# A gated delta-rule mixer on one core: where the two delta spreads and the key normalisation stand among the decay steps

**Profiler page.** How to read it: one execution, slowest core, us unless ns; L and a number is a source line. 1 busy time by engine, 2 the same in 40 slices (tenths; PEclk the granted TensorE clock), 3 DMA queues, 4 the chain that set the end, 5 groups by cost and what they waited for, 6 DMA issues and landing times. The chain is left out here.

```text
span 2510.9 us, 52953 instructions
## 1 busy us (share of the span) xinstructions
PE 2270.2 (90%) x18501; PEld 2183.4 (87%) x18501; DVE 1882.2 (75%) x4934; ACT 1288.5 (51%) x3437; POOL 999.8 (40%) x1072
## 2 busy tenths in 40 slices
PE   3699999999999999999999999728999999999998
PEld 2599889898898898899898998718999999999997
DVE  2589989899999999999999998568645554554543
ACT  2445555555555555555555554225445555554543
POOL 2233343443443443443443433134444444444443
PEclk7799999999999999999999999858999999999999
DMA  1112222222222222222122221132223332333222
GB/s 58 26 37 44 41 52 46 41 52 45 42 52 41 45 51 44 44 52 44 42 52 43 44 47 40 29 108 70 39 42 77 83 75 45 77 54 65 45 43 28
DMA packets 346696, 125.57 MB, mean 50 GB/s; under 512 B 280944, under 2 KB 339776, under 8 KB 346304
## 3 DMA queue, kind: packets, MB, share of 16 engines
q1 hardware_dynamic: 321344, 88.48, 15.9%
q0 software_dynamic: 25088, 33.70, 8.3%
HBM read 54.69 MB, written 33.88 MB: 35 GB/s over the span
## 5 line engine op out<-in xcount | busy, mean ns | idle before, releaser
L1729 POOL DMA_INDIRECT out_dram<-ys,row_col x128 | 213.5, 1668 | 396.9 <-DVE ys L1429 377.4
L1033 PE MATMUL rec_banks<-ap,d_diag 128*128 128x96 f32 x2048 | 248.4, 281 | 75.9 <-DVE d_diag L760 75.9
L1033 PEld LDWEIGHTS rec_banks<-ap,d_diag 128*128 128x128 f32 x2048 | 240.0, 196 | 88.2 <-issue 88.1
L1597 PE MATMUL bank<-w_hi,act_hi 128*128 128x256 f32 x1024 | 288.3, 282 | 0.0
L1599 PE MATMUL bank<-w_hi,act_lo 128*128 128x256 f32 x1024 | 288.2, 281 | 0.0
L1598 PE MATMUL bank<-w_lo,act_hi 128*128 128x256 f32 x1024 | 288.2, 281 | 0.0
L1401 DVE TENSOR_TENSOR act_lo<-act_full,act_hi 128x512 fp32r<-128x512 f32 x256 | 174.0, 690 | 114.5 <-ACT act_hi L1529 112.5
L1073 PE MATMUL gram<-mk,k_diag 128*128 128x96 f32 (+2 forms) x2048 | 250.6, 283 | 1.2 <-DMA k_diag<-k_pair 1.2
L1073 PEld LDWEIGHTS gram<-mk,k_diag 128*128 128x128 f32 x2048 | 245.1, 200 | 3.1 <-DMA k_diag<-k_pair 3.1
L964 PE MATMUL rec_banks<-mk,s_diag 128*128 128x96 f32 x2048 | 246.5, 273 | 1.3 <-DVE s_diag L242 1.3
L964 PEld LDWEIGHTS rec_banks<-mk,s_diag 128*128 128x128 f32 x2048 | 239.0, 192 | 1.9 <-DVE s_diag L242 1.9
(11 more groups left out here) (286 smaller groups left out, 6686.9 us busy)
## 6 DMA issues: line engine op xcount, KB each, us to landing
k_diag<-k_pair SPq DMA_DIRECT2D x256, 64.0 KB, 2.3
t_diag<-t_pair SPq DMA_DIRECT2D x128, 128.0 KB, 3.5
w_raw<-in_L_ffn_w_dram SPq DMA_DIRECT2D x16, 1024.0 KB
x<-in_L_attn_x_dram SPq DMA_DIRECT2D x64, 128.0 KB
xr<-in_L_attn_x_dram SPq DMA_DIRECT2D x64, 128.0 KB
out_dram<-x SPq DMA_DIRECT2D x64, 128.0 KB
h_rows<-h SPq DMA_DIRECT2D x64, 128.0 KB
tok<-h_rows,row_col POOLq DMA_INDIRECT x128, 2.8
```

The lines of the kernel that those rows point to most:

```text
L1033: ins = pe.matmul(twice(h_, j), d_diag[:, u].rearrange("p g i -> p (g i)"), repeated(moving), start=False, stop=True, skip_group_check=True)
L1597: pe.matmul(out_, w_up.bitcast(F32R), x_up.bitcast(F32R), start=start, stop=False)
L1729: pool.indirect_dma_start(out_rows, bass.IndirectOffsetOnAxis(ap=row_col[:, t, pair:pair + 1], axis=0), ys[:, q % RING, i, :], None, compu ...
```

**Timings so far.**

| | us |
|---|---|
| median of 3 runs (lowest, highest) | 2503.33 (2503.28, 2506.37) |
| the profiled execution's own time | 2512.66 |
| its span in the profile | 2510.9 |
| PE busy | 2270.2 (90%) |
| DVE busy | 1882.2 (75%) |
| ACT busy | 1288.5 (51%) |
| POOL busy | 999.8 (40%) |

**Reference program.**

```python
q, k, v = heads(x @ Wq), heads(x @ Wk), heads(x @ Wv)      # x: (8, 1024, 256), 16 heads of 16
q = _l2norm(q) / math.sqrt(D)
k = _l2norm(k)
dt = jax.nn.softplus(x @ Walpha + dt_bias)
alpha = jnp.exp(-jnp.exp(A_log) * dt)                       # the decay
beta = jax.nn.sigmoid(x @ Wbeta)

def step(state, inp):
    q_t, k_t, v_t, a_t, b_t = inp
    state = a_t[..., None, None] * state
    stored = jnp.einsum('bhij,bhj->bhi', state, k_t)
    delta = b_t[..., None] * (v_t - stored)
    state = state + jnp.einsum('bhi,bhj->bhij', delta, k_t)
    o_t = jnp.einsum('bhij,bhj->bhi', state, q_t)
    return (state, o_t)
```

**Change tried.** The constants that share out the substitution rows and decay steps change, and with them the place of three things in DVE's program order. Before, the order in a step is: decay steps 0 to 7 with rows between them, the scaling of keys and queries, the spread of half 0, decay steps 8 and 9, the spread of half 1, the rest of the decay steps and rows. After, it is: decay steps 0 to 2, the spread of half 0, the scaling of keys and queries, the spread of half 1, decay steps 3 to 14 with rows between them. In the steps that are not `first`, row 12 moves from ahead of these to behind them. No instruction is added or taken away.

```diff
--- before.py
+++ after.py
@@ -253,9 +253,8 @@
 
             DECAY = 12 + len(LOG1P)
 
-            ROWS = (((10, 13), (1, 1)), ((13, C - 1), (1, 6)), ((C, C), (6, 10)))
-            EARLY_DECAY = 8
-            MID_DECAY = 10
+            ROWS = (((10, 12), (1, 1)), ((12, C - 1), (1, 6)), ((C, C), (6, 10)))
+            EARLY_DECAY = 3
             LANES = 2 + 2 * (C - 2)
             LOADS = 12 + HP
             SETUP_POOL = 18
@@ -743,14 +742,13 @@
                                 if solving and row + part // 2 < end:
                                     solve_row(even, row + part // 2, part % 2 == 1)
 
-                        def rows_and_decays(place, part0, j0, j1, rest=True):
+                        def rows_and_decays(place, part0, j0, j1):
 
                             for j in range(j0, j1):
                                 if act_on(c):
                                     decay_step(base, j)
                                 rows(place, part0 + j - j0, part0 + j - j0 + 1)
-                            if rest:
-                                rows(place, part0 + j1 - j0, 2 * C)
+                            rows(place, part0 + j1 - j0, 2 * C)
 
                         def spread_delta(h_):
 
@@ -813,6 +811,7 @@
                             wait(v, "expz_done", c)
                             wait(v, "beta_done", c - 1)
                         rows_and_decays(0, 2, 0, EARLY_DECAY)
+                        spread_delta(0)
                         if act_on(c):
 
                             wait(v, "inv_done", c)
@@ -824,10 +823,8 @@
                                     scalar=1e12,
                                     in1=qkbank[:, m * E:(m + 1) * E].rearrange("p (u i) -> p u i", i=C),
                                     op0=ALU.min, op1=ALU.mult).then_inc(M[name], 1)
-                        spread_delta(0)
-                        rows_and_decays(1, 0, EARLY_DECAY, MID_DECAY, rest=False)
                         spread_delta(1)
-                        rows_and_decays(1, MID_DECAY - EARLY_DECAY, MID_DECAY, DECAY - 3)
+                        rows_and_decays(1, 0, EARLY_DECAY, DECAY - 3)
                         if act_on(r):
 
                             for h_ in range(2):
```

**Forecast.** PE and DVE were taken as one chain, both nearly without a gap. DVE could save 50.9 + 15 = 66 us and PE 73.3; a quarter off for new waits left about 48 us, so 2455 us, between 2432 and 2484.

**Outcome.** Faster: a run takes 1.0% less time than it did.

| | before | after |
|---|---|---|
| median, us (4 runs each) | 2504.85 (2503.28 to 2506.99) | 2479.64 (2478.63 to 2484.45) |
| ratio, 95% interval | | 0.9895 (0.9883 to 0.9908) |
| span of the profiled execution, us | 2510.9 | 2478.4 |
| PE busy, us | 2270.2 | 2261.5 |
| DVE busy, us | 1882.2 | 1904.6 |

The kernel is faster by 25.2 us, about 1%. DVE is busy for 22.4 us more than before, although it executes the same instructions.

The account below looks back on a forecast made before the run.

Parts of the forecast that it names:

- The spread can start 1.6 us sooner, and PE's wait for it vanishes: First spread right behind the reciprocal, about 1.6 us sooner; PE's 1.39 us wait before the outer products nearly vanishes (73.3 us total).
- DVE's wait for the copied state goes with it, as 0.8 us more of decay steps also comes in front of the turn: DVE's waits before its turn, 50.9 us in 40, mostly vanish; about 0.8 us more decay steps follow the second spread.
- About three more pairs of decay step and row in the steps called first, 15 us in all: On DVE, about three more pairs of work that stood alone, 0.15 to 0.2 us each, some 15 us over 32 steps.
- A quarter off the 66 us for new waits, as PE gets full, which gave 48 us: From DVE's possible saving of 66 us, a quarter deducted for new waits as PE gets nearly as full: about 48 us.
- DVE waits for the delta matmuls at the early spread, and the late decay chain holds up PE, the way to a slower kernel: Late decays hold up PE's transposes; 0.3 us in each of 60 steps, nothing gained: 2521 us; chance of slower 0.06.

**Why the prediction was half right.**

The main cause of the outcome: starting DVE's two spreads of the delta sooner took away PE's wait for them and DVE's wait for the state; but the same move put short SBUF operations beside a product of POOL (128x256, called `og` in the kernel) that had lain under a spread reading PSUM, and these are held: they last until it ends. The kernel is 25.2 us faster (2504.85 to 2479.64 us, ratio 0.9895, 0.9883 to 0.9908). With that product cut from 128x256 to 128x16, most of its result left at zero, the changed kernel took 2455.86 us where the kernel before took 2510.94, a ratio of 0.9784, while the same cut left the kernel before where it was (1.0005). With it DVE's held time fell by 0.74 us a step and the step by 0.43 us, so DVE paces the mixer there. The figures per step here are means over DVE's instructions from about 206 to 1490 us, and a hold is what an instruction takes beyond the shortest of its form, where that is over 0.25 us.

- **The spread can start 1.6 us sooner, and PE's wait for it vanishes: right.** It started right behind the reciprocal, 0.26 us after the latter's start, against 1.99 us before. PE's wait for the spread fell from 73.3 to 1.0 us.
- **DVE's wait for the copied state goes with it, as 0.8 us more of decay steps also comes in front of the turn: right, but the 0.8 us was too small.** The wait fell from 50.9 to 7.2 us. From the end of the second spread to where DVE was ready for the turn it was 2.17 us before and 4.11 after, holds included, 1.9 us more. How much of the wait went by the earlier spreads, and how much by that later turn, no run separates. That the new order is needed is shown: with the new sharing of rows alone the kernel took 2508.65 us, ratio 0.9995, with that wait still at 48.7 us.
- **About three more pairs of decay step and row in the steps called first, 15 us in all: right in kind, too small.** DVE's time per step that is neither wait nor hold fell by 0.85 us in these steps, where three pairs at 0.15 to 0.2 us give 0.45 to 0.6; over 32 steps 0.85 us is 27 us. No run separates the pairs from the rest of the new order in it. In the other steps it fell by 0.15 us, which the prediction didn't count, and there the sharing of rows matters: with the old sharing and the new order it was 0.33 us more in these steps, and the kernel took 2494.39 us, ratio 0.9934 against 0.9895, at the same waits. A row then stood alone ahead of the spread and decay steps alone behind it.
- **A quarter off the 66 us for new waits, as PE gets full, which gave 48 us: this is the step that failed.** The measured gain was 25. (A quarter off 66 us leaves 49.5, not 48.) What was deducted, about 0.3 us a step, was mis-sized and of the wrong kind. New waits on PE did come, 36.2 us for the modulated rows that POOL makes and 19.8 us for the squares (7.2 before), but DVE's idle time fell by 0.75 us a step all the same. The loss was inside DVE's busy time: 0.77 us a step more of held instructions, 0.53 of it at the one product. The sum took each operation at its duration before, wherever it was moved to. The trace of the kernel before had shown both sides of it: a decay step of 16 columns, else 0.17 us, took 0.59 us beside a product of POOL, and the product `og` lay under the second spread at no cost.
- **DVE waits for the delta matmuls at the early spread, and the late decay chain holds up PE, the way to a slower kernel: did not happen.** DVE's wait for the first half was 10.9 us in four waits, 11.5 us in four before. The decays did come later: ACT waited for them 25.1 us in 55 waits, which it did not before, but PE did not wait for ACT's copy of them.
- **The time:** 2479.64 us was within 2432 to 2484, close to the upper end, on the side that the holds explain.

The holds agree with the Trainium skill, SBUF — State Buffer, section "Who interferes with whom": a VectorE instruction with two SBUF inputs contends with a GpSimd instruction that reads SBUF, and whichever comes first keeps the shared ports for its whole duration, while one with at most one SBUF input outside the 2-port modes doesn't contend. Here the products and sums of the rows (two SBUF inputs) grew from about 0.2 to 0.7 us where they met POOL, and the second spread, with one input in PSUM, took 1211 to 1225 ns in each record with `og` wholly under it, and 1207 to 1225 ns after the change, without it. All that was held, before and after, had two SBUF inputs or was a TENSOR_SCALAR with one; a decay step of the latter kind lasted up to 714 ns, and no run shows in which mode it ran. A transpose (one SBUF input) was never held, nor was any operation with an input in PSUM: DVE's product of 128x512 into `ap`, with one input in PSUM, took 657 to 661 ns where it started under a POOL instruction in the changed kernel, and 664 to 668 ns elsewhere.

The account in microseconds per step closes: idle -0.75, held +0.77, the remainder -0.50, together -0.48 of 23.74. Over about 64 steps that is 31 us, near the 32.5 us between the two profiled spans; the medians differ by 25.2.

**What to carry to other kernels.**

Before DVE work is moved, look at what POOL runs at the new place: a long operation that reads PSUM can cover a POOL product at no cost, and a row of short SBUF operations can't. Held time hides in busy time, so compare the longest duration of each form with its shortest and lay the slow ones beside POOL's timeline; the wait tables show none of it. Two dependent chains of short operations did best here when they were mixed one by one: a row that stood alone ahead of the spread, with decay steps alone behind it, cost 0.33 us in each step of that kind.

**What the runs showed of the hardware.**

- A DVE operation of 16 columns that takes 0.17 us took 0.65 and 0.58 us when it started 0.11 and 0.20 us behind the start of a POOL product or sum of about 0.75 us, and ended 0.03 us after it; one of 52 columns took 0.72 us and ended 0.06 us after POOL's. In this kernel such holds add up to 3.24 us of each 23.74 us step before the change, a seventh of DVE's time.
- The POOL product that came first was nearly unmoved by the meeting: `og` took 722 to 732 ns before and 722 to 798 ns after. Where DVE came first, POOL paid: its sum of 128x256 into `x` took 0.73 us in one step of the changed kernel (at 800.38 us) and 1.10 us in the next (at 825.08 us), where a DVE scan of two SBUF inputs had started 0.09 us before it.
- A short DVE operation that needs the result of the one in front of it starts about 0.21 us after it, and one of another chain fits between the two at next to no cost: four lone decay steps took 0.80 us, while in the changed kernel a decay step started at 816.46, a row's sum at 816.58 and the next decay step at 816.68 us.
